# Self-attention's preparation and the mixture's input at other places in the engines' order

## What was changed

On all engines the pieces of work are the same; their places in the order change. The first half's input moves from step 5 to 9 of the last batch, its query and key products from 7 to 11, its value products from step 9 to behind pair 0's scores. The second half's input stands ahead of pair 1's transposes, its query and key products behind them, its value products ahead of pair 3's values. The output projection of the first half of self-attention comes one pair earlier, and the mixture's input for that half ahead of pair 7's values. VectorE, ScalarE and GpSimd are reordered to match.

```diff
@@ TensorE, first_half_stage @@
                 if s == 1:
                     output_product(0)
-                if s == 5:
+                if s == 9:
                     attention_input(0)
-                if s == 7:
+                if s == 11:
                     query_key_products(0)
-                if s == 9:
-                    self_value_products(0)
...
                     if i.reg is None and i.k == B and s == 0:
                         self_scores(0)
+                        self_value_products(0)
@@ TensorE, pairs @@
             output_product(1)
             for j in range(NP):
-                if j + 1 < NP and j != HP - 1:
+                if j + 1 < NP:
                     self_scores(j + 1)
+                if j == 1:
+                    attention_input(1)
                 transpose_probs(j)
+                if j == 1:
+                    query_key_products(1)
                 if j > 0:
                     transpose_values(j - 1)
-                self_values(j)
-                if j == 1:
-                    attention_input(1)
-                if j == 2:
-                    query_key_products(1)
                 if j == HP - 1:
                     self_value_products(1)
-                    self_scores(HP)
-                if j == HP + 1:
+                if j == NP - 1:
+                    mixture_input(0)
+                self_values(j)
+                if j == HP:
                     attention_output(0)
-            mixture_input(0)
             transpose_values(NP - 1)
             gate_logits(0)
@@ VectorE, first_half_stage @@
                 if s == 2:
                     add_output(0)
-                if s == 3:
+                if s == 6:
                     normalize(0)
-                if s == 4:
+                if s == 8:
                     rms_scale(0, 9)
-                if s == 8:
+                if s == 11:
                     take_keys(0)
-                if s >= 9:
-                    odd_keys(s - 9)
+                    for j in range(HP - 1):
+                        odd_keys(j)
@@ VectorE, later_stages @@
                 score_shift(0)
                 odd_keys(HP - 1)
                 add_output(1)
                 score_max(1)
-                score_shift(1)
                 normalize(1)
+                score_shift(1)
+                rms_scale(1, 11)
                 self_divide(0)
                 score_max(2)
-                rms_scale(1, 11)
                 score_shift(2)
+                take_keys(1)
                 self_divide(1)
                 score_max(3)
                 score_shift(3)
-                take_keys(1)
-                self_divide(2)
                 odd_keys(HP)
-                self_divide(3)
+                self_divide(2)
                 for j in range(HP, NP):
                     if j + 1 < NP:
                         odd_keys(j + 1)
                     score_max(j)
                     score_shift(j)
-                    if j > HP:
-                        self_divide(j - 1)
+                    self_divide(j - 1)
+                    if j == NP - 2:
+                        add_attention(0)
...
-                add_attention(0)
+                rms_scale(0, 12)
                 self_divide(NP - 1)
-                mixture_norm(0)
+                mixture_sum(0)
@@ ScalarE, first_half_stage @@
-                if s == 2:
+                if s == 5:
                     layer_rstd(0)
-                if s == 3:
+                if s == 7:
                     rms_rstd(0, 9)
-                if s == 6:
+                if s == 9:
                     take_input(0)
-                if s == 8:
+                if s == 11:
                     take_queries(0)
-                if s == 10:
-                    take_self_values(0)
@@ ScalarE, later_stages @@
+                take_self_values(0)
                 self_exp(0)
+                take_probs(0)
                 layer_rstd(1)
-                take_probs(0)
+                rms_rstd(1, 11)
                 self_exp(1)
-                rms_rstd(1, 11)
+                take_input(1)
                 take_probs(1)
                 take_output(0)
                 self_exp(2)
-                take_input(1)
+                take_queries(1)
                 take_probs(2)
                 take_output(1)
                 self_exp(3)
-                take_queries(1)
                 take_probs(3)
...
                     take_output(j - 1)
                     round_weights(j - 2)
+                    if j == NP - 2:
+                        rms_rstd(0, 12)
+                mixture_take(0)
+                take_output(NP - 1)
                 for j in range(NP - 2, W_PIECES):
                     round_weights(j)
-                rms_rstd(0, 12)
-                take_output(NP - 1)
-                mixture_take(0)
                 gate_exp(0)
@@ GpSimd, later_stages @@
-                for j in range(W_PIECES):
-                    weights_low(j)
-                for c in range(2):
-                    po.wait_ge(sig["r2_hi"], c + 1)
...
+                for j in range(NP - 3):
+                    weights_low(j)
+                input_low(0)
+                for j in range(NP - 3, W_PIECES):
+                    weights_low(j)
+                input_low(1)
```

More of the change, by code:

```diff
@@ L1343, in later_stages @@
             def later_stages():
[L1345 to L1348, removed]
-                score_shift(1)
-                normalize(1)
-                self_divide(0)
-                score_max(2)
-                rms_scale(1, 11)
[L1354 to L1357, removed]
-                take_keys(1)
-                self_divide(2)
-                odd_keys(HP)
-                self_divide(3)
[L1362 to L1366, removed]
-                    if j > HP:
-                        self_divide(j - 1)
                 def add_attention(c):
@@ L1375, in add_attention, with mixture_sum @@
                     sum_squares(c, c + 3)
-                def mixture_norm(c):
+                score_shift(0)
+                odd_keys(HP - 1)
+                add_output(1)
+                score_max(1)
+                normalize(1)
+                score_shift(1)
+                rms_scale(1, 11)
+                self_divide(0)
+                score_max(2)
+                score_shift(2)
+                take_keys(1)
+                self_divide(1)
+                score_max(3)
+                score_shift(3)
+                odd_keys(HP)
+                self_divide(2)
+                for j in range(HP, NP):
+                    if j + 1 < NP:
+                        odd_keys(j + 1)
+                    score_max(j)
+                    score_shift(j)
+                    self_divide(j - 1)
+                    if j == NP - 2:
+                        add_attention(0)
+                def mixture_sum(c):
                     p = pairs[c]
-                    rms_scale(c, 12 + c)
                     step(dv.tensor_tensor(acc[:, p, :], xn3[:, p, :], x_sb[:, p, :], ALU.add))
@@ L1448, in later_stages @@
                     if m == MIX_STEPS["rms"]:
-                        mixture_norm(1)
+                        rms_scale(1, 13)
+                        mixture_sum(1)
             first_steps = steps_taken[0]
@@ L1985, in weights_low, with input_low @@
                                      w_hi[:, weight_piece(j)].bitcast(F32), ALU.subtract).then_inc(sig["w_lo"], 1)
-                for j in range(W_PIECES):
-                    weights_low(j)
-                for c in range(2):
+                def input_low(c):
                     po.wait_ge(sig["r2_hi"], c + 1)
```

## What the kernel has to compute

```python
x = x + mamba2(layernorm(x))                 # state-space block
x = x + cross_attention(layernorm(x), ctx)   # 16 heads of 8, 1500 keys of ctx for each batch
x = x + ffn(layernorm(x))

def ffn(x):                                  # the part that the change reorders
    h = x + self_attention(rmsnorm(x, ln1))  # 16 heads of 8, softmax over the 56 tokens of a batch
    return h + moe(rmsnorm(h, ln2))          # 8 experts, top 2, silu(x w1) * (x w3) @ w2
```

## Where the time went without the edit

| | before |
|---|---|
| median of 3 runs | 560.31 us |
| profiled execution, its own time | 556.01 us |
| its span | 554.2 us |
| TensorE (PE) busy | 519.7 us, 94% |
| VectorE (DVE) busy | 384.4 us, 69% |
| ScalarE (ACT) busy | 329.1 us, 59% |
| GpSimd (POOL) busy | 316.9 us, 57% |
| PE's share of the chain that ended last | 84% |
| mean granted clock of TensorE | 0.971 |

### One profiled run, no edit

One profiled execution on the slowest core, in us unless ns is written; L12 is line 12 of the kernel. 1 busy time (PEld: TensorE's weight loads), 2 busy tenths in 40 slices (PEclk: granted clock), 3 DMA queues, 4 the chain that ended last, 5 costly groups with the idle time before them and its releaser, 6 DMA issues.

```text
span 554.2 us, 16250 instructions
## 1 busy us (share of the span) xinstructions
PE 519.7 (94%) x6073; PEld 429.5 (78%) x6073; DVE 384.4 (69%) x761; ACT 329.1 (59%) x468; POOL 316.9 (57%) x275
## 2 busy tenths in 40 slices
PE   7899797999999999999999999999989777899996
PEld 7476476888888888888888888888876556799995
DVE  4977774567777777777777777776753877556754
ACT  1653466577767776777667767676665467353421
POOL 7475874868778779788787787784042153200000
PEclk9899899799999999999999999999998999699999
DMA  8608375546837648558376485583500400000001
GB/s 231 144 1 175 107 159 156 122 119 126 184 91 168 146 95 185 126 122 186 94 156 152 89 184 134 124 181 73 103 2 2 154 1 3 0 1 2 1 2 37
DMA packets 23584, 57.34 MB, mean 103 GB/s; under 512 B 7414, under 2 KB 16631, under 8 KB 23284
## 3 DMA queue, kind: packets, MB, share of 16 engines
q1 hardware_dynamic: 23540, 56.77, 44.1%
HBM read 18.03 MB, written 0.46 MB: 33 GB/s over the span
## 4 chain that ended last, share of the span: by engine, by line
PE 84%; DVE 7%; ACT 3%; issue 2%; DMA 1%; POOL 1%; POOLq 0%; ACTq 0%; DVEq 0%
PE st L497 26%; PE mx L497 21%; PE pv L497 19%; PE ms L497 17%; DVE part_max L1173 2%; DVE s_max L1260 1%; DMA x_sb<-in_x 1%; DMA ctx<-in_ctx_t 1%; DVE s_rel L1266 1%; DVE ffn L1024 0%; PE mx L895 0%; DVE stats L1014 0%; DVE ffn L1310 0%; ACT pt L1682 0%; DVE xn L1024 0%
## 5 line engine op out<-in xcount | busy, mean ns | idle before, releaser
L1173 DVE TENSOR_REDUCE part_max<-mx 128x1 f32<-128x500 f32 x329 | 221.1, 678 | 90.4 <-PE mx L497 90.1
L1484 ACT ACTIVATE p<-st 125x896 f32<-125x896 f32 x192 | 176.2, 918 | 88.0 <-PE st L497 85.3
L497 PE MATMUL mx<-k_hi,q_blk 128*128 128x500 f32 x329 | 144.5, 441 | 2.2 <-DVE part_max L1173 1.6
L497 PEld LDWEIGHTS st<-q_stack,k_stack 97*125 97x125 f32 x768 | 112.4, 191 | 11.4 <-issue 2.9
L497 PE MATMUL st<-q_stack,k_stack 97*125 97x224 f32 x768 | 119.4, 278 | 0.6 <-ACT q_stack L1477 0.6
L497 PE MATMUL pv<-p,v 125*32 125x112 f32 x3072 | 95.1, 264 | 1.4 <-ACT p L1484 1.4
L497 PEld LDWEIGHTS pv<-p,v 125*32 125x32 f32 x3072 | 71.2, 110 | 22.3 <-issue 17.8
L497 PEld LDWEIGHTS mx<-k_hi,q_blk 128*128 128x128 f32 x329 | 63.5, 193 | 21.1 <-DVE part_max L1173 12.0
L1791 POOL TENSOR_TENSOR c_hi<-ctx,ones 128x500 fp32r<-128x500 f32 x39 | 39.8, 1020 | 46.0 <-DMA ctx<-in_ctx_t 23.2
L1803 POOL TENSOR_TENSOR k_lo<-k_f,k_hi 128x500 fp32r<-128x500 f32 x48 | 60.2, 1255 | 3.8
L1800 POOL TENSOR_TENSOR k_hi<-k_f,ones 128x500 fp32r<-128x500 f32 x48 | 49.0, 1021 | 8.6 <-ACT k_f L1466 4.5
(11 more groups left out here) (244 smaller groups left out, 678.1 us busy)
## 6 DMA issues: line engine op xcount, KB each, us to landing
k_stack<-k_hi SPq DMA_DIRECT2D x128, 187.5 KB, 4.7
ctx<-in_ctx_t SPq DMA_DIRECT2D x48, 250.0 KB, 2.7
k_stack<-k_lo SPq DMA_DIRECT2D x64, 187.5 KB, 4.9
w<-in_w SPq DMA_DIRECT2D x1, 2048.0 KB, 8.2
fw<-in_fw SPq DMA_DIRECT2D x1, 1029.0 KB, 11.7
xw<-in_xw SPq DMA_DIRECT2D x1, 516.0 KB, 3.7
mw<-in_mw SPq DMA_DIRECT2D x1, 450.5 KB, 5.0
x_sb<-in_x SPq DMA_DIRECT2D x1, 448.0 KB, 4.4
```

The source lines that it names most:

```text
L497: return pe.matmul(o, lhs, rhs, start=start, stop=stop, skip_group_check=True)
L1173: dv.tensor_reduce(part, scores, AX, ALU.max).then_inc(mx_read, 1)
L1484: ac.activation(split(p_sb[s % PB][:, :]), st[s % 2][0:CK, :, 0:HALF], ACT.Exp) \
```

## A guess before measuring

TensorE was taken to set the pace except where it waits for a chain through VectorE and ScalarE. Terms 1.5 + 1.5 + 3.3 + 2.5 = 8.8 us took 560.31 to 551.5 us, range 545.5 to 558.5.

## On the chip

Run time went down by 0.74%.

| | before | after |
|---|---|---|
| median of 19 runs each | 560.15 us (555.67 to 563.55) | 555.55 us (550.81 to 557.29) |
| ratio, 95% interval | | 0.9926 (0.9902 to 0.9949) |
| profiled execution, its span | 554.2 us | 554.7 us |
| its mean granted clock | 0.971 | 0.967 |
| from the start of output_product(0) to the end | 147.4 us | 145.2 us |

The change made the kernel about 4.1 us faster (0.74% of 560 us; 2.9 to 5.5 by the interval), about half of the 8.8 us forecast. The mean granted clock over all executions is 0.968 after (19 executions) and 0.968 before (25, taken beside the experiments). The two profiled spans hide this: the one after came to output_product(0) 2.7 us later, ahead of all that the change touches. In it TensorE waited 5.89 us near 99 us for a part of the context where it waited 2.93 us before.

A forecast was written before the change was run, and what follows sets the result against it.

The forecast's parts named there:

- First half: Last batch: input asked for four steps later returns 1.9 us waiting and 1.5 us slow products, minus 2 us: net +1.5 us.
- The cost: Last batch, VectorE: take_keys, three odd_keys and the even ones stand ahead of mask_values, and so of output_product(1): minus 2 us.
- Second half: Pairs 1 to 5: 2.43 us wait ahead of pair 5's scores goes, pair 1 waits an estimated 1 us: +1.5 us.
- Tail: Pair 7's values to first expert product: 6.8 us falls to about 2.5, add_attention(0) delays pair 7 about 1 us: +3.3 us.
- Clock: First 24 expert products, 7.47 us: a shorter idle stretch keeps the granted clock up more often, +2.5 us, likelier than not.

The follow-up runs named there:

- second pair of kernels: Kernel after with the second half's query and key products behind pair 1's values: 0.9984 of before; the same plus pair 4's exponential ahead of value copies and weight roundings: 0.9914.

## Review

### Why the prediction was wrong

The direction was right, and 555.55 us lies inside the range, but 8.8 us were forecast and about 4.1 us came. The main cause: the first half's move and the tail gained, and the second half's move, booked as a gain of 1.5 us, cost. Alone, the first half's move gave 0.9948 of the time before (2.9 us less), the second half's move 1.0044 (2.5 us more). In the profile of the whole change the stretch between the output products lost 3.3 us and the tail 5.1, while pairs 0 to 6 took 6.1 us more. More than half of that stood behind an order on ScalarE that the prediction did not look at (3.6 us came back in the profile with one exponential moved), and most of this part was time at the lower clock. A further 2.5 us were booked for the clock at the first expert, and 0.1 us came.

- **First half, +1.5 us forecast.** Right in kind, too small. Between the two output products the time fell by 3.29 us; with this move alone the kernel took about 2.9 us less. The wait of 1.92 us and the slow products went, as said. The cost was over-sized, 2 us where TensorE's other idle time there grew by 0.3 us: the pair mask does stand behind VectorE's odd_keys, but TensorE fills part of that time with pair 0's scores and the value products, which no longer stand in the last batch.
- **Second half, +1.5 us forecast.** This is the step that failed. It took the 2.43 us wait ahead of pair 5's scores as time that comes back once pair 4's keys come early. The wait went, and others came: 2.31 us ahead of pair 2's scores, because normalize(1) stands ahead of pair 1's shift on VectorE, 1.06 us for pair 4's keys, and 1.63 us for pair 4's exponential. In sum TensorE was idle 5.55 us between the second output product and pair 4's transposes, where it was idle 4.94 before: none of the wait came back. Pair 4's exponential stood 2.38 us behind its shift, behind the value copies (1.26 us) and two weight roundings (1.14 us) on ScalarE. Before, ScalarE did the same copies and roundings while pair 4's keys were missing, and they cost nothing. TensorE also ran at the lower clock, from 440 to 444 and from 457 to 464 us. That made 1.1 us of the 1.72 us that were lost up to pair 4, and about 2.8 us of the 3.88 that pair 4 grew by; another 1.1 us of these is the output projection, which came over from pair 5.
- **What showed it.** With pair 4's exponential moved ahead of the copies, and nothing else changed, the time was 0.9884 of before where the change had 0.9926, and from the first output product to the end the profile lost 3.6 us; idle time made 0.4 us of that up to the end of pair 4, the clock nearly all of the rest. A second pair of kernels that differ in this move alone measured 0.9984 and 0.9914, with intervals apart. The mean granted clock over all executions rose from 0.968 to 0.973 and from 0.965 to 0.973 with it. So this order costs, by 2.4 to 3.9 us, mostly through the clock. But the clock does not fall there each time: in the trace of the second half's move alone the same wait of 1.63 us stood at the same place, and the products behind it ran at full speed. What decides it was not found.
- **Query and key products ahead of pair 1's values.** I first held these 2 us for a separate cost. Putting them behind the values made the kernel 3.2 us slower, and VectorE waited 5.4 us for them; but with the exponential's move as well, the same order of products made it wait 3.8 us, and the stretch took 6.4 us, as in the change (6.3). The 3.2 us are thus at least in part the clock, and the products' place is worth nothing that these runs can tell.
- **Tail, +3.3 us forecast, 4.3 less 1 for pair 7.** The terms measured 5.12 less 1.52 in the profile: 3.6 us. But with this part alone the kernel took 0.9985 of before (0.9953 to 1.0017), at most 2.6 us less; a part of the gain did not show there. In its trace the missing time lies in longer stretches at the lower clock ahead of the tail, in code of which some was not changed, so whether this is given back each time, or was chance in that set of runs, stays open.
- **Clock, +2.5 us forecast.** 0.1 us came, for two reasons. The idle stretch of 3.07 us ahead went, but 2.42 us of waiting now stand ahead of pair 7's transposes, and the clock fell again, behind the first expert products instead of ahead of them. And behind the slow products stood a second bound: the second 12 expert products could not start before the first silu was done and used, and it waited on ScalarE for the gates' exponential and a table load of 1.28 us. In the kernel before this chain ended 4.4 us behind the first expert product, and 12 products at full clock and what follows took 2.6 us after it in the kernel after, so the 7.46 us could not fall below an estimated 7.0, where the prediction counted on 5. The stretch was 7.3 to 7.5 us in both kernels and in five of the six variants; in the sixth it was 8.3 us, with TensorE idle 1.70 us for that chain.
- **The sum.** The four terms were added as if independent. The parts measured alone give 0.9948 x 1.0044 x 0.9985 = 0.9977, the change as a whole 0.9926. The intervals are about 0.3% each, so this is not shown to be interplay, but nothing shows that the terms add either.

### What to carry to other kernels

When a wait is removed by bringing its producer forward, list what each in-order engine did during that wait: work that was free there now stands ahead of the next link of the chain. Move that link (here one exponential) ahead of it in the same edit. Before time is booked for a slow or waiting stretch, look for the second chain that runs beside it. And when a reordering gains or loses more than its waits add up to, read the granted clock of all executions, and not of one trace, before the order itself is praised or blamed.

### What the runs showed of the hardware

The granted clock fell behind short waits. In the kernel before it fell behind an idle stretch of 1.92 us in the last batch, in the kernel after behind one of 1.63 us ahead of pair 4's transposes, while TensorE was busy 2.37 of the 4 us before, this wait among them. But it didn't fall every time. With the first half's move alone, pair 4's stretch ran the code of before, in which the clock had stayed up, and the clock was down from about 454 to 458 us. With the second half's move alone the same 1.63 us wait had the same products at the same distances ahead of it as in the kernel after (TensorE busy 5.31 of 8 us there, 5.32 in the kernel after), and the clock stayed at 1.00.

Summed over 404 to 500 us in windows of 2 us, (1 - granted clock) x 2 us gives 6.8 us before, 6.8 after, 5.1 with the first half's move alone, 8.5 with the second half's, 6.8 with the mixture's, 3.4 with pair 4's exponential ahead, 10.3 with the products behind, 3.4 with both. These are single traces: the two smallest sums belong to the two fastest kernels, but the largest belongs to a kernel at 0.9984 of before. The mean granted clock over all executions says the same more safely: 0.968 before (25 executions; 0.967 over 16 taken beside the last two kernels), 0.968 after, 0.970 with the first half's move alone, 0.965 with the second half's, 0.968 with the mixture's, 0.973 with the exponential ahead, 0.965 with the products behind, 0.973 with both. So the change left the sum of lower clock as it was and moved it to other places, and the gain of the exponential's move is for the most part the clock: 0.005 and 0.008 of 555 us are 3 and 4 us, where 2.4 and 3.9 were measured. The Trainium skill, "TensorE: Matmul & The Clock Gate", "What's actually happening", says that the gate goes by how busy TensorE has been recently. By that rule a stretch of many short waits can count as much as one long one; that this is what happened here was not tried.
